# Choosing the two experts of each token by operations over a whole job, under another merging order

## The edit

For each job, and for the dense batch, the MAX8 and the index search per group of 128 tokens go. In their place the new function choose_two works on all groups at once: the maximum over the eight scores, a comparison with it, a scan that counts the equal ones within a token, and an operation that keeps the first of them; then the chosen score is lowered by 3e38 and the same four are done again. Every one of the nine operations waits for the one before it. In layer 0 the choice is made on the exponentials, the two maxima are the unnormalised weights, and so the reciprocal of the sum, the product with it, the products of masks and scores and their sum go too; the small constant 1e-20 is multiplied by the sum instead. In layer 1 these remain. The constant expert_no goes, and the constant within takes its place. ORDER is another merging of the same steps; of its 52 changed lines the first and the last are shown.

```diff
--- before.py
+++ after.py
@@ -72,52 +72,52 @@
             self.wait_empty(w, before)
 
 ORDER = (
-    "AAAAAAAAAAPAAAAWAAAAAAAWAAAAWAAokAksoWAosqkWAoskksqAoqwAskAwoWwAqqwAwsoqAsowqkkswAwoqsoqsowAsAAwAoqwwqossoAq"
...
-    "GQIFJZIFOGFOGQJFQOIGOFGIJOGFFQQIFOGJOGFIOIGIFQOOFOIJGIJFJOFIGIQJOIQIQOJQJQJQQJQJQGQQ"
+    "AAAAAAAAAAAWAAAWoAAAAAWAAAAAAAAPoAsAksqAwoqAsAowqWAosAwwsAoqsoqqWwsoqswAkwokqsoqAwsokwsoqksWAoqsWAokqsAokAww"
...
+    "QIJQZFOGIGGGSJSJGQGGGFJQJGGGOOGFGQQJOQFQJIOFOFJOQJQJIQGFQOIIFJQGJQGGOJQIGGQFOQIIOIII"
 )
@@ -217,10 +217,10 @@
         identh = sb("identh", [P, P], F16)
         before = sb("before", [P, P])
         ones = sb("ones", [P, P])
-        expert_no = sb("expert_no", [P, E])
         NTHR = MOST * T // P
         thr, blk_no = sb("thr", [P, NTHR]), sb("blk_no", [1, NBT * MOST_BLOCKS])
         run = {n: sb(f"run_{n}", [P, E, n]) for n in sorted(set(JT))}
+        within = sb("within_token", [P, MT, E])
         neg_half = sb("neg_half", [P, TT])
         tb = sb("tanh_base", [P, 1])
         lam_mul, lam_add = sb("lam_mul", [P, 1]), sb("lam_add", [P, 1])
...
@@ -353,9 +353,7 @@
 
         g_lg, g_sel = (sb(f"g_{n}", [P, MT, E]) for n in ("lg", "sel"))
         g_e = g_sc = g_lg
-        g_top = sb("g_top", [P, MT, 8])
-        g_idx = sb("g_idx", [P, MT, 8], U32)
-        g_idf = sb("g_idf", [P, MT, 2])
+        g_count = sb("g_count", [P, MT, E])
         g_mx, g_sum, g_rs, g_den, g_rd = (sb(f"g_{n}", [P, MT]) for n in ("mx", "sum", "rs", "den", "rd"))
         pick = sb("pick", [P, 2, MT, E])
         pick_sc = sb("pick_sc", [P, 2, MT, E])
...
@@ -1539,6 +1537,20 @@
             def bc(ap):
                 return ap.unsqueeze(2).broadcast_to([P, ap.shape[1], E])
 
+            def flat(ap):
+                return ap.rearrange("p j e -> p (j e)")
+
+            def choose_two(by, left, count, chosen, tops):
+
+                restart = flat(within[:, 0:by.shape[1], :])
+                for nth, values, picked, top in ((0, by, chosen[0], tops[0]), (1, left, chosen[1], tops[1])):
+                    if nth:
+                        step(dve.scalar_tensor_tensor(out=flat(left), in0=flat(chosen[0]), scalar=-3e38, in1=flat(by), op0=ALU.mult, op1=ALU.add))
+                    step(dve.tensor_reduce(top, values, AX.X, ALU.max))
+                    step(dve.tensor_tensor(picked, values, bc(top), ALU.is_equal))
+                    step(dve.tensor_tensor_scan(flat(count), restart, flat(picked), 0.0, ALU.mult, ALU.add))
+                    step(dve.scalar_tensor_tensor(out=flat(picked), in0=flat(count), scalar=1.0, in1=flat(picked), op0=ALU.is_equal, op1=ALU.mult))
+
             def m_centre(q, i):
                 own = slice(i * TT, (i + 1) * TT)
                 lg = psum(f"lg{q}.{i}")[:, 0:TT * E].rearrange("p (j e) -> p j e", e=E)
@@ -1560,25 +1572,13 @@
 
             def d_choose(b):
                 g = dense_g[b]
-                sc, sel, idx = g["sc"], g["sel"], g["idx"].bitcast(U32)
-                numbers = expert_no[:].unsqueeze(1).broadcast_to([P, TT, E])
+                sc, sel = g["sc"], g["sel"]
                 wt.wait_ge(d_exp, b - DENSE[0] + 1)
                 step(dve.tensor_reduce(g["sum"], sc, AX.X, ALU.add))
                 step(dve.reciprocal(g["rs"], g["sum"]))
                 step(dve.tensor_tensor(sc, sc, bc(g["rs"]), ALU.mult))
                 step(dve.tensor_tensor(sel, sc, gate_bias[:].unsqueeze(1).broadcast_to([P, TT, E]), ALU.add))
-                dve.sem_inc(s_turn_dve, 1)
-                for j in range(TT):
-                    ins = dve.max(g["top"][:, j, :], sel[:, j, :])
-                step(ins)
-                dve.sem_inc(s_turn_dve, 1)
-                for j in range(TT):
-                    ins = dve.max_index(idx[:, j, :], g["top"][:, j, :], sel[:, j, :])
-                step(ins)
-                step(dve.tensor_copy(g["idf"], idx[:, :, 0:2]))
-                steps[0] += 1
-                dve.tensor_tensor(g["pick0"], numbers, bc(g["idf"][:, :, 0]), ALU.is_equal).then_inc(g_step, 1)
-                step(dve.tensor_tensor(g["pick1"], numbers, bc(g["idf"][:, :, 1]), ALU.is_equal))
+                choose_two(sel, sel, g["count"], (g["pick0"], g["pick1"]), (g["top0"], g["top1"]))
                 step(dve.tensor_tensor(g["pick0"], g["pick0"], g["pick1"], ALU.add))
                 dve.tensor_tensor(g["gate"], g["pick0"], sc, ALU.mult).then_inc(d_chosen, 1)
 
@@ -1606,41 +1606,32 @@
                 s, n = JOBS[q][0], JT[q]
                 own = gate12[:, q % RJ, :, 0:n]
                 e_, sc, sel, sums, rs = g_e[:, 0:n, :], g_sc[:, 0:n, :], g_sel[:, 0:n, :], g_sum[:, 0:n], g_rs[:, 0:n]
+                den, rd = g_den[:, 0:n], g_rd[:, 0:n]
+                picks = [pick[:, c, 0:n, :] for c in range(2)]
                 chosen, upto, earlier = (by_expert(f, q) for f in (chosen_f, upto_f, earlier_f))
                 wt.wait_ge(g_exp, q + 1)
                 step(dve.tensor_reduce(sums, e_, AX.X, ALU.add))
-                step(dve.reciprocal(rs, sums))
-                step(dve.tensor_tensor(sc, e_, bc(rs), ALU.mult))
-                by = sc
-                if s == "D":
-                    by = sel
+                if s == "B":
+                    choose_two(e_, sel, g_count[:, 0:n, :], picks, (own[:, 0, :], own[:, 1, :]))
+                else:
+                    step(dve.reciprocal(rs, sums))
+                    step(dve.tensor_tensor(sc, e_, bc(rs), ALU.mult))
                     step(dve.tensor_tensor(sel, sc, gate_bias[:].unsqueeze(1).broadcast_to([P, n, E]), ALU.add))
-                dve.sem_inc(s_turn_dve, 1)
-                for j in range(n):
-                    ins = dve.max(g_top[:, j, :], by[:, j, :])
-                step(ins)
-                dve.sem_inc(s_turn_dve, 1)
-                for j in range(n):
-                    ins = dve.max_index(g_idx[:, j, :], g_top[:, j, :], by[:, j, :])
-                step(ins)
-                step(dve.tensor_copy(g_idf[:, 0:n, :], g_idx[:, 0:n, 0:2]))
-                dve.tensor_tensor(pick[:, 0, 0:n, :], expert_no[:].unsqueeze(1).broadcast_to([P, n, E]), bc(g_idf[:, 0:n, 0]), ALU.is_equal).then_inc(g_step, 1)
-                steps[0] += 1
-                step(dve.tensor_tensor(pick[:, 1, 0:n, :], expert_no[:].unsqueeze(1).broadcast_to([P, n, E]), bc(g_idf[:, 0:n, 1]), ALU.is_equal))
+                    choose_two(sel, sel, g_count[:, 0:n, :], picks, (den, rd))
                 step(dve.tensor_tensor(chosen.rearrange("p e j -> p j e"), pick[:, 0, 0:n, :], pick[:, 1, 0:n, :], ALU.add))
                 step(dve.tensor_tensor_scan(upto_f[:, 0:E * n], run[n][:, :, :].rearrange("p e j -> p (e j)"),
                                             chosen_f[:, 0:E * n], 0.0, ALU.mult, ALU.add))
                 dve.tensor_tensor(earlier, upto, chosen, ALU.subtract).then_inc(chosen_in, 1)
-                for c in range(2):
-                    ins = dve.tensor_tensor(pick_sc[:, c, 0:n, :], pick[:, c, 0:n, :], sc, ALU.mult)
-                    steps[0] += 1
-                    ins.then_inc(g_step, 1)
-                wt.wait_ge(g_step, steps[0])
-                step(dve.tensor_reduce(own, pick_sc[:, :, 0:n, :], AX.X, ALU.add))
-                if s == "B":
-                    den, rd = g_den[:, 0:n], g_rd[:, 0:n]
+                if s == "D":
+                    for c in range(2):
+                        ins = dve.tensor_tensor(pick_sc[:, c, 0:n, :], pick[:, c, 0:n, :], sc, ALU.mult)
+                        steps[0] += 1
+                        ins.then_inc(g_step, 1)
+                    wt.wait_ge(g_step, steps[0])
+                    step(dve.tensor_reduce(own, pick_sc[:, :, 0:n, :], AX.X, ALU.add))
+                else:
                     step(dve.tensor_tensor(den, own[:, 0, :], own[:, 1, :], ALU.add))
-                    step(dve.tensor_scalar(den, den, 1e-20, None, ALU.add))
+                    step(dve.scalar_tensor_tensor(out=den, in0=sums, scalar=1e-20, in1=den, op0=ALU.mult, op1=ALU.add))
                     step(dve.reciprocal(rd, den))
                     step(dve.tensor_tensor(own, own, rd.unsqueeze(1).broadcast_to([P, 2, n]), ALU.mult))
                 dve.sem_inc(gates_in, 1)
```

More of the change, by code:

```diff
@@ L120 @@
-    "GQIFJZIFOGFOGQJFQOIGOFGIJOGFFQQIFOGJOGFIOIGIFQOOFOIJGIJFJOFIGIQJOIQIQOJQJQJQQJQJQGQQ"
+    "AAAAAAAAAAAWAAAWoAAAAAWAAAAAAAAPoAsAksqAwoqAsAowqWAosAwwsAoqsoqqWwsoqswAkwokqsoqAwsokwsoqksWAoqsWAokqsAokAww"
+    "AsAAowwkqqqwAwwwsqAwWAAAAPWAAWAAAAAACAACAAPAPAoAAAPAAAosAPsoPqsAowAwPkAqwksAkqowqAskWoPsPkPkoqskoqsoqAqowsAA"
+    "wsoqqswAwoPwsoAwPwAqqsoAqswPAPoqwAosqsqwwAPkwAwWPAwPAAAWAWAAXAAPAPAPAAAWAKAAAXAoAARAkXoPsRqAAAAwXPososAqkACo"
+    "kePsqXKkoXXXksXXqwoAwAwsAPXPAqoqsowwksqoskkAqoPwAPsqRPwwwAosPPRqoMsqoAwTAsUqToLqwUssMAUwLPwUUMVToqNVATsLRVLq"
@@ new lines @@
+    "UVAwUMAwTwNLqZeKwAUKeUAMVURVAPTLLUAVUAAZMCLPNAAZPPVUTAKLMNAUUePRLAAPASAUKALSVURVAKUXZPAAXAeLAPALVATVAeUosZNV"
```

(53 more changed lines are left out.)

## The program it belongs to

```python
# layer 0, after a layernorm
scores = softmax(xt @ Wg.T)                       # 8 experts
w, idx = top_k(scores, 2)
w = w / (w.sum(axis=-1, keepdims=True) + 1e-20)
y = sum over the two experts of w * (silu(xt @ W1[e].T) * (xt @ W3[e].T)) @ W2[e].T
# layer 1, after a layernorm
scores = softmax(xt @ gate_w.T)
_, idx = top_k(scores + gate_bias, 2)
weights = take_along_axis(scores, idx, axis=1)    # without the bias, not normalised
y = the same form with these weights, plus two shared experts for every token
```

## The kernel as it stood

| | before |
|---|---|
| median of 3 runs | 1695.45 us (1693.98 to 1698.94) |
| time of the profiled execution (its span) | 1690.1 us |
| TensorE busy | 1368.6 us, 81% of the span, 9192 matmuls |
| VectorE (DVE) busy | 1369.1 us, 81%, 2543 instructions |
| ScalarE (ACT) busy | 944.7 us, 56%, 1667 instructions |
| GpSimd (POOL) busy | 924.9 us, 55%, 544 instructions |
| HBM traffic | 361.6 MB, 214 GB/s over the span |

### Profiler output for the unedited kernel

One profiled execution on the slowest core, in us unless ns is written; L12 is line 12 of the kernel. 1 busy time (PEld: TensorE's weight loads), 2 busy tenths in 40 slices (PEclk: granted clock), 3 DMA queues, 4 the chain that ended last, 5 costly groups with the idle time before them and its releaser, 6 DMA issues.

```text
span 1690.1 us, 29123 instructions
## 1 busy us (share of the span) xinstructions
PE 1368.6 (81%) x9192; PEld 921.8 (55%) x9192; DVE 1369.1 (81%) x2543; ACT 944.7 (56%) x1667; POOL 924.9 (55%) x544
## 2 busy tenths in 40 slices
PE   6778999998999869989896578789577865857788
PEld 2453778765776547765564436556335532534365
DVE  6897887989997879869994887689689488757946
ACT  2313455467657746676546565685645763576551
POOL 1104040872742864638688768610578567763686
PEclk9997999999999989998998689899878988988999
DMA  8903365858984869877777878997588668886963
GB/s 276 259 11 98 112 182 162 208 173 281 281 248 138 266 196 282 247 210 257 234 219 174 243 241 225 303 299 272 168 266 230 165 207 270 224 220 214 301 126 69
DMA packets 293904, 361.58 MB, mean 214 GB/s; under 512 B 33752, under 2 KB 234360, under 8 KB 293496
## 3 DMA queue, kind: packets, MB, share of 16 engines
q1 hardware_dynamic: 251512, 328.12, 62.1%
q0 software_dynamic: 42240, 31.61, 10.4%
HBM read 306.09 MB, written 55.50 MB: 214 GB/s over the span
## 4 chain that ended last, share of the span: by engine, by line
issue 14%; PE 10%; DVE 8%; POOL 8%; DMA 6%; ACT 5%; SPq 1%; POOLq 0%; DVEq 0%; ACTq 0%
POOL x L885 6%; DMA x<-outs,slot_idx 3%; DVE arena_c L1521 2%; DMA arena_c<-bc_rows 2%; POOL rows L866 2%; PE bank L1097 1%; PE bank L1117 1%; DVE arena_c L1516 1%; DMA xg<-rows 1%; DVE arena_c L1507 1%; PE bank L1062 1%; PE bank L990 1%; PE bank L1106 1%; PE bank L908 0%; ACT yrow L1324 0%
## 5 line engine op out<-in xcount | busy, mean ns | idle before, releaser
L885 POOL DMA_INDIRECT x<-outs,slot_idx x240 | 487.8, 2033 | 180.8 <-issue 89.3
L866 POOL DMA_INDIRECT rows<-xrow,slot_idx x240 | 350.9, 1462 | 249.6 <-ACT xrow L1226 94.8
L990 PE MATMUL bank<-arena_c,ident 128*128 128x512 f32 x512 | 270.2, 658 | 73.2 <-DVE arena_c L1507 73.2
L1521 DVE TENSOR_TENSOR_SCAN arena_c<-arena_c 128x1024 f32<-128x1024 f32 x128 | 295.3, 2309 | 1.5 <-ACT arena_c L1279 0.7
L908 PE MATMUL bank<-xT_ring,mix 128*128 128x128 f16 (+1 forms) x1296 | 243.9, 226 | 52.9 <-DVE mix L1698 16.5
L909 PE MATMUL bank<-xT_ring,mix 128*128 128x128 f16 (+1 forms) x1296 | 243.2, 225 | 0.0
L910 PE MATMUL bank<-xT_ring,mix 128*128 128x128 f16 (+1 forms) x1296 | 243.1, 225 | 0.0
L1062 PE MATMUL bank<-mix 128*128 128x128 f32 (+1 forms) x1296 | 183.3, 286 | 34.6 <-ACT yrow L1324 22.5
L1062 PEld LDWEIGHTS bank<-mix 128*128 128x128 f32 (+1 forms) x1296 | 166.7, 198 | 69.5 <-issue 64.5
L908 PEld LDWEIGHTS bank<-xT_ring,mix 128*128 128x128 f16 (+1 forms) x1296 | 139.9, 108 | 97.9 <-issue 69.4
L990 PEld LDWEIGHTS bank<-arena_c,ident 128*128 128x128 f32 x512 | 97.7, 208 | 169.3 <-DVE arena_c L1507 87.9
(11 more groups left out here) (223 smaller groups left out, 2355.5 us busy)
## 6 DMA issues: line engine op xcount, KB each, us to landing
arena_c<-bc_rows SPq DMA_DIRECT2D x256, 512.0 KB, 5.6
mix<-weights_B SPq DMA_DIRECT2D x168, 352.0 KB, 4.3
mix<-weights_B SPq DMA_DIRECT2D x168, 192.0 KB
xg<-rows SPq DMA_DIRECT2D x156, 129.0 KB, 4.3
outs<-yrow SPq DMA_DIRECT2D x156, 128.0 KB
mix<-weights_D SPq DMA_DIRECT2D x144, 128.0 KB, 3.3
mix<-weights_D SPq DMA_DIRECT2D x144, 64.0 KB
rows<-mix SPq DMA_DIRECT2D x3, 2580.0 KB, 13.2
```

Of the source, the lines that this page charges most:

```text
L866: pool.indirect_dma_start(out=xs_d[q % ROW_SETS], out_offset=bass.IndirectOffsetOnAxis(ap=slot_idx[:, q % RJ, c, j:j + 1], axis=0), in_=xr ...
L885: pool.indirect_dma_start(out=x[:, b, j, :], out_offset=None, in_=y_d[q], in_offset=bass.IndirectOffsetOnAxis(ap=slot_idx[:, q % RJ, c, i ...
L990: last = pe.matmul(bank[C_BANKS[h]][:], ident[:], half(hb[:, n % RR, :], h), start=(n == 0), stop=(n == NS - 1))
L1521: dve.tensor_tensor_scan(hb[:, n % RR, :], dA[:, n % RDA, :], hb[:, n % RR, :], 0.0, ALU.mult, ALU.add).then_inc(c_scan.sem, 1)
```

## Expected

Neither VectorE nor TensorE, each 81% busy, was taken to bound the kernel alone. The choice saves 13.6 us of VectorE, perhaps half (7 us) reaching the end, and the order nothing: 1688 us, range 1672 to 1703.

## On the chip

New time over old: 1.0047, so close to no change.

| | before | after |
|---|---|---|
| median of 20 runs | 1691.22 us (1677.85 to 1699.34) | 1705.43 us (1685.38 to 1723.72) |
| ratio to before | | 1.0047 (95% interval 1.0024 to 1.0069) |
| span of the profiled execution | 1690.1 us | 1710.1 us |
| TensorE busy | 1368.6 us | 1363.9 us |
| VectorE busy, instructions | 1369.1 us, 2543 | 1343.4 us, 2194 |

A forecast was written before the change was run, and what follows sets the result against it.

The forecast's parts named there:

- the choice would give less than the fall in instructions: VectorE, scores to placed rows: nine dependent operations save 1.1 us per 16-group job in layer 1, 2.7 us in layer 0.
- jobs of 8 groups: VectorE's choice in the smaller jobs: 1.1 us saved in layer 0, nothing in layer 1, because of the steps' fixed part.
- The predicted sum of 13.6 us: VectorE time saved by the choice over all jobs: 3 x 2.7 + 3 x 1.1 + 2 x 1.1 us, 0.8% of the span.
- half of this would reach the end: Of VectorE's 13.6 us perhaps half, 7 us, shortens the run; transfers and TensorE fill the rest.
- nothing in the middle of the forecast: Merging order of all steps: moves steps against neighbours without removing work; given no gain or loss, but most of the width.
- the other side: New order makes VectorE or TensorE wait once more per job for a transfer, nine jobs: 1706 us; chance of slower 0.17.

The follow-up runs named there:

- the last part of the order alone: Wide choice with the old merging order up to step 2580 of 4944 and the new order for the rest, against the kernel before: 1687.49 us, ratio 0.9988.

## Looking back

### Why the prediction was wrong

**The main cause.** The new merging order costs about 1%, and what it costs lies in one stretch. With the old choice kept and the order alone changed the kernel took 1.0106 of before (1.0063 to 1.0150). With the wide choice and only the steps between the choices of jobs B 2+3 and B 4+5 merged as in the new order it took 1.0086 (1.0050 to 1.0122), where the wide choice with the old order throughout took 0.998 (0.9953 to 1.0006). In that stretch, 231 us long, TensorE and VectorE are both busy for over 90% of the time, and the new merging puts VectorE behind operations that aren't ready: the gather of a batch's rows (6.4 us), ScalarE's silu (6.6 us; in other profiles its exponentials, 4.8 us), GpSimd's powers of a layernorm (4.1 us). VectorE idles for 32.2 us in it in place of 18.2, with the same 358 instructions, and the stretch takes 13 us more. That the loss sits in this stretch is shown by the times; that it consists of these waits is read from the profiles, and no run took them away one by one.

**The steps that held.** The prediction said that the choice would give less than the fall in instructions: 1.1 us in a job of layer 1 with 16 groups, 2.7 in one of layer 0. VectorE took 1.3 us less from the sum to the gates in the one (6.46 against 7.77) and 2.9 in the other (5.48 against 8.38); for jobs of 8 groups it was 1.5 and not 1.1 in layer 0, and 0.3 and not nothing in layer 1. The predicted sum of 13.6 us is thus about 16. It also said that half of this would reach the end, 7 us: with the choice alone the kernel took 0.998 of before, about 3 us less, with an interval from 8 us less to 1 us more, so this step stands within its uncertainty.

**The step that failed.** The merging order had been given nothing in the middle of the forecast, on the ground that it removes no work; no row was read for what it does to the waits. It was worth about +1%, some 17 us, against the 0.2% that the choice gave. (Another 4 us of the forecast's 1688 us are its base: it started from 1695.45 us, the median of three runs, where twenty gave 1691.22. Set against that, 1705.43 us is further off than the range's end at 1703 makes it look.)

The prediction did name the other side: with the new order VectorE or TensorE would wait once more per job for a transfer, over nine jobs, and the kernel take 1706 us, at a chance of 0.17 of being slower. It had the direction right, and that its price agrees with the measured median is luck. The loss isn't spread over nine jobs but sits in one stretch; of the waits there one is for a transfer (6.4 us), the others are for ScalarE, GpSimd and TensorE; and the one long wait for a transfer that recurred elsewhere was worth nothing.

The profile before held a hint. In this stretch, from 309 to 540 us, it has:

```profile
309.00:540.00 231.00, 215.62 (x1737) 156.22 (x1735) 215.31 (x403) 142.78 (x267) 125.82 (x66) 1.00 0.75 225
```

TensorE and VectorE are each busy for 93% of it, so with the same work no order could gain more than some 15 us there, and nothing bounds what one could lose; the mean of 81% over the span hid it. Where both engines have room, an order may gain more: from the slots of D 4+5 to those of D 6, where VectorE was busy for 132 of 178 us and TensorE for 120, the profiles with the new order show 164 to 171 us and those with the old 174 to 179.

**What looked like the cause and was not.** In all three profiles with the whole new order VectorE waited 10 to 14 us near 850 us for one row of the selective scan, because SyncE's queue stood for 14 to 18 us on a job's unfinished scatters. Taken over alone into the old order, the some 320 steps of the new one around this place (from the choice of job D 0+1 on) brought the wait in full (13.9 us), and the kernel took 0.9967 of before (0.9933 to 1.0000). With the old merging of these steps in the changed kernel the wait fell to 5.4 us, and the kernel took 1.0108. How the time is caught up is seen in part: in the profile with the wait in the old order the slots of B 6+7 were written 6.4 us later than before, and those of D 4+5 only 1.3 us later (1361.8 against 1360.5). That execution ended late all the same, at 1697.5 us, 10 us over its kernel's median; here the times speak and not the profile. Putting the loads of that job's rows up to 52 steps later only changed what VectorE waited for (14.4 us for ScalarE), and the kernel took 1.0153.

**What stays open.** The old order for the stretch from B 2+3 to B 4+5 and the new for all else wasn't run; it would show whether the whole loss goes with it. Which of the waits in the stretch costs what isn't known either. Why the profiles show 259 to 265 us between the slots of B 6+7 and D 2+3 under the new order was left, since the last part of the order alone took 0.9988.

### What to carry to other kernels

When a change comes with another merging of many chains, time the two apart, the change under the old order and the old code under the new one. Before that, look for the stretches in which two engines are each above 90% busy, and ask there which operation the new order puts in front of ready work. The longest wait in a profile is a candidate and not a cause: a 14 us wait that recurred from profile to profile was worth nothing, while a stretch with several waits of 2 to 7 us and two full engines was worth 1%. Joining the old and the new order at a step, and timing each half, found the place that the waits didn't.
